# Moving the first norm and its transposes into the chunk pipeline of a fused sequence-mixing, attention and expert kernel

**Trace summary.** How to read it: one execution, slowest core, us unless ns; L and a number is a source line. 1 busy time by engine, 2 the same in 40 slices (tenths; PEclk the granted TensorE clock), 3 DMA queues, 4 the chain that set the end, 5 groups by cost and what they waited for, 6 DMA issues and landing times. The chain is left out here.

```text
span 2571.8 us, 51133 instructions
## 1 busy us (share of the span) xinstructions
PE 2154.0 (84%) x19173; PEld 963.6 (37%) x19174; DVE 1892.2 (74%) x2512; ACT 1469.3 (57%) x2047; POOL 657.3 (26%) x753
## 2 busy tenths in 40 slices
PE   3888746989999999999999999999885499999930
PEld 2444421222222222222222222222342399999820
DVE  7776524788889988998999999998774344444456
ACT  1344322567677777777777777888673233333335
POOL 4000015125535234222220000000054233333313
PEclk9899876799899999999999999999886699999965
DMA  2022234342523322411130000002154411111162
GB/s 86 28 72 83 83 84 78 55 102 100 127 99 120 83 71 90 103 62 61 50 78 29 28 17 28 1 29 69 53 180 172 162 50 49 49 49 49 39 203 76
DMA packets 103773, 196.03 MB, mean 76 GB/s; under 512 B 11552, under 2 KB 71456, under 8 KB 101408
## 3 DMA queue, kind: packets, MB, share of 16 engines
q1 hardware_dynamic: 79120, 99.64, 14.4%
q0 software_dynamic: 24464, 93.78, 10.6%
HBM read 91.67 MB, written 101.58 MB: 75 GB/s over the span
## 5 line engine op out<-in xcount | busy, mean ns | idle before, releaser
L1020 ACT ACTIVATE raw<-a_R 128x1024 f32<-128x1024 f32 (+3 forms) x1152 | 1090.2, 953 | 407.1 <-PE a_R L1266 380.2
L1083 DVE TENSOR_REDUCE a_mx<-a_R 128x2 f32<-128x1024 f32 (+1 forms) x1024 | 1188.9, 1204 | 155.7 <-PE a_R L1282 64.9
L1311 PE MATMUL a_O<-raw 128*17 128x256 f32 (+4 forms) x8960 | 702.6, 386 | 26.9 <-ACT raw L1020 17.9
L1282 PE MATMUL a_R<-raw,a_Q 48*128 48x512 f16 (+3 forms) x2304 | 439.3, 378 | 96.3 <-DMA raw<-v_d 30.5
L1266 PE MATMUL a_R<-a_Q,raw 49*128 49x512 f16 (+3 forms) x2304 | 440.7, 379 | 22.7 <-DVE a_mx L1083 16.3
L926 POOL TENSOR_SCALAR_AFFINE_SELECT raw<-raw 128x256 f32<-128x256 f32 x256 | 103.9, 406 | 1051.6 <-ACT raw L1020 1050.2
L1266 PEld LDWEIGHTS a_R<-a_Q,raw 49*128 49x128 f16 x2304 | 111.5, 93 | 497.4 <-issue 244.3
L1499 ACT ACTIVATE e_g<-e_H,k_tri 128x256 f32<-128x256 f32 x312 | 130.7, 470 | 265.1 <-PE e_H L1551 265.1
L1311 PEld LDWEIGHTS a_O<-raw 128*17 128x17 f32 x8960 | 152.3, 96 | 293.7 <-issue 227.5
L1282 PEld LDWEIGHTS a_R<-raw,a_Q 48*128 48x128 f16 x2304 | 112.0, 94 | 287.5 <-ACT raw L1020 163.1
L1551 PE MATMUL e_H<-e_xT,raw 128*128 128x256 f16 x1872 | 212.7, 274 | 6.1 <-DVE e_xT L1508 6.1
(11 more groups left out here) (219 smaller groups left out, 1677.3 us busy)
## 6 DMA issues: line engine op xcount, KB each, us to landing
places_d<-k_h POOLq DMA_DIRECT2D x45, 780.0 KB, 7.2
k_h<-in_w POOLq DMA_DIRECT2D x16, 1024.0 KB, 6.3
wt_d<-a_parts POOLq DMA_DIRECT2D x16, 1024.0 KB, 4.5
raw<-wt_d SPq DMA_DIRECT2D x16, 1024.0 KB, 16.6
e_x<-places_d SPq DMA_DIRECT2D x39, 260.0 KB, 2.8
qk_d<-f_parts SPq DMA_DIRECT2D x8, 1024.0 KB, 5.4
a_Q<-qk_d SPq DMA_DIRECT2D x48, 128.0 KB, 5.0
raw<-qk_d SPq DMA_DIRECT2D x48, 128.0 KB, 9.5
```

Source lines behind the costliest of these rows:

```text
L1020: act.activation(Pt[:, n % P_SLOTS, :, c0:], R[:, 2 * slot:2 * slot + 2, c0:], ACT.Exp, scale=HD ** -0.5 / (QK_SCALE * QK_SCALE)).then_inc ...
L1083: dve.tensor_reduce(row.rearrange("p (b a t) -> p b a t", b=2, a=2)[:, :, pr, t], R[:, 2 * slot:2 * slot + 2, 0:width], AX.X, ALU.max).the ...
L1282: mm = pe.matmul(R[:, 2 * slot + b, at:at + width], queries(q)[rows, pair, t * P:(t + 1) * P], Kt[rows, pair, kk * CHUNK:kk * CHUNK + widt ...
L1311: mm = pe.matmul(O[h * VW:h * VW + HD + 1, cols], V[:, kk * TPC + j, g * GROUP + h, :], Pt[:, (2 * step + h // 2) % P_SLOTS, h % 2, cols], ...
```

**Old kernel.**

| what | us or share |
|---|---|
| median of three runs | 2569.83 |
| the profiled execution, its own time | 2574.22 |
| span of its profile | 2571.8 |
| TensorE / VectorE / ScalarE / GpSimd busy in the span | 84% / 74% / 57% / 26% |
| last constants land, ScalarE's first work begins | 14.31 |
| eighth chunk of x: VectorE's last statistics begin | 23.41 |
| last store of the front is issued | 363.54 |
| first score matmul of attention | 393.19 |

**Reference program.**

```python
x = x + layernorm(attn(layernorm(x)))        # block 1, here called the front
    # attn(u): gate = sigmoid(conv7(u) + gate_b);  cand = tanh(conv7'(u) + cand_b)   depthwise, along rows
    #          h[t] = decay * h[t-1] + gate[t] * cand[t]
    #          y = h @ out_w.T + out_b + u
    #          out = y * rsqrt(mean(y*y) + eps) * norm_w
x = x + layernorm(ffn(layernorm(x)))         # block 2: attention of 16 heads, then 8 experts, 2 used per row
    # its q, k, v projections of layernorm(x) are also computed in the front
```

**Modification.** The whole-input part is taken apart. Statistics (`stats0`), the square root (`deviation0`) and the normalization (`apply0`) of a chunk become pieces three chunks ahead; its transposes (`transpose1`) and copies (`lifted`) pieces two chunks ahead. The statistics end in `bn_aggr` in place of the arithmetic over all tiles. Both transposes now use banks `T`, where the first alternated between `T` and `Q`. The waits for all of `uT` become waits for the chunks that are needed. Every loop over chunks in the front, GpSimd's too, is written out. The new lists, and the pieces:

```diff
-            for c in range(-1, 3):
-                step(c, c % 2)
-            with fori(1, CHUNKS // 2 - 1) as i:
-                for b in range(2):
-                    step(2 * i + (1 + b), 1 - b)
-            for c in range(CHUNKS - 1, CHUNKS + 2):
-                step(c, c % 2)
+            for c in range(-3, CHUNKS + 2):
+                for work, lag in pieces:
+                    if 0 <= c + lag < CHUNKS:
+                        work(c + lag, (c + lag) % 2)
...
+            def deviation0(c, b):
+                act.wait_ge(s["var0"], c + 1)
+                ge(act, s["rs0"], c - 1)
+                act.activation(sm0[:, 1, b], sm0[:, 0, b], ACT.Sqrt).then_inc(s["sd0"], 1)
+
+            def lifted(c, b):
+                for h in range(DH):
+                    act.wait_ge(s["tr1"], DH * c + (h + 1))
+                    act.copy(uT[:, h, c * CHUNK + PAD:(c + 1) * CHUNK + PAD], T[h][:, :]).then_inc(s["ut_done"], 1)
...
-            pipeline(act.Fori, (tanhs, 0), (turned, -2), (high, -2), (v_out, -2), (squares, -1), (normed, -1),
-                     (deviation, -1))
+            pipeline((tanhs, 0), (lifted, 2), (turned, -2), (high, -2), (v_out, -2), (squares, -1), (deviation0, 3),
+                     (normed, -1), (deviation, -1))
...
+            def stats0(c, b):
+                dve.wait_ge(x_loaded[b], 16 * (c // 2 + 1))
+                ge(dve, s["mv0"], TPC * (c - 1))
+                for t in range(TPC):
+                    dve.bn_stats(st0[:, b, t], X[:, c * TPC + t]).then_inc(s["st0"], 1)
+                pause(dve, s["st0"], TPC * (c + 1), s["passed"])
+                ge(dve, s["us_done"], TPC * (c - 1))
+                for t in range(TPC):
+                    dve.bn_aggr(mv0[:, b, t], st0[:, b, t]).then_inc(s["mv0"], 1)
+                dve.wait_ge(s["mv0"], TPC * (c + 1))
+                ge(dve, s["sd0"], c - 1)
+                dve.tensor_scalar(sm0[:, 0, b], mv0[:, b, :, 1], LN_EPS, None, ALU.add).then_inc(s["var0"], 1)
+
+            def apply0(c, b):
+                dve.wait_ge(s["sd0"], c + 1)
+                dve.reciprocal(sm0[:, 2, b], sm0[:, 1, b]).then_inc(s["rs0"], 1)
+                dve.wait_ge(s["rs0"], c + 1)
+                ge(dve, s["tr1"], DH * (c - 1))
+                ge(dve, s["ub_done"], c - 1)
+                for t in range(TPC):
+                    dve.tensor_scalar(us[:, b, t], X[:, c * TPC + t], mv0[:, b, t, 0:1], sm0[:, 2, b, t:t + 1],
+                                      ALU.subtract, ALU.mult).then_inc(s["us_done"], 1)
...
-            pipeline(dve.Fori, (scan, 0), (residue(0), -2), (taps_of(0, 1), 1), (residue(1), -2), (taps_of(2), 1),
-                     (residue(2), -2), (taps_of(3), 1), (residue(3), -2), (branch, -1), (taps_of(4), 1), (moments, -1),
-                     (variance, -1), (taps_of(5), 1), (scale, -1), (taps_of(6), 1), (moments2, -1), (norm2, -1))
+            pipeline((stats0, 3), (scan, 0), (residue(0), -2), (diagonals, 2), (taps_of(0, 1), 1), (residue(1), -2),
+                     (taps_of(2), 1), (residue(2), -2), (taps_of(3), 1), (residue(3), -2), (branch, -1), (taps_of(4), 1),
+                     (moments, -1), (variance, -1), (taps_of(5), 1), (scale, -1), (apply0, 3), (taps_of(6), 1),
+                     (moments2, -1), (norm2, -1))
...
-            def transpose1(c, i, b):
-                if not isinstance(i, int):
-                    pe.wait_ge(s["ut_done"], DH * (c - 1))
-                for mm in transposes(c, lambda t, h: us[:, b, t, h * P:(h + 1) * P], s["us_done"], (T, Q)[b]):
+            def transpose1(c, b):
+                ge(pe, s["u2T"], DH * (c - 4))
+                for mm in transposes(c, lambda t, h: us[:, b, t, h * P:(h + 1) * P], s["us_done"], T):
                     mm.then_inc(s["tr1"], 1)
...
             def stage2b(c, b):
                 ge(pe, s["u2T"], DH * c)
+                pe.wait_ge(s["ut_done"], DH * min(CHUNKS, c + 5))
                 for mm in transposes(c, lambda t, h: u2[:, t, h * P:(h + 1) * P], s["u2"], T):
                     mm.then_inc(s["tr2"], 1)
...
-            pipeline(pe.Fori, (stage1, 0), (stage2b, -2), (stage3, -2), (stage2, -1))
+            pipeline((stage1, 0), (transpose1, 2), (stage2b, -2), (stage3, -2), (stage2, -1))
```

More of the change, by code:

```diff
@@ L108, in front_phase @@
         uT = m.sb("uT", [P, DH, S + 2 * PAD])
[L109 to L112, removed]
+        st0 = m.sb("st0", [P, 2, TPC, 6])
+        mv0 = m.sb("mv0", [P, 2, TPC, 2])
+        sm0 = m.sb("sm0", [P, 3, 2, TPC])
         us = m.sb("us", [P, 2, TPC, D])
@@ L144, in front_phase @@
         s = {n: m.sem(n) for n in (
-            "passed x_even x_odd ident0 ident1 exp_done diag_done ones stats1 mom var1 sd1 rstd1 us_done tr1 "
+            "passed x_even x_odd ident0 ident1 exp_done diag_done ones st0 mv0 var0 sd0 rs0 us_done tr1 "
             "ut_done ub_done gate_conv tap tanh_g tanh_c gated scan proj y ssq z stz mvz a1 sdz a2 r x1 stx mvx "
@@ L160, in front_phase, with pipeline @@
         CONSTS = 16 * len(consts)
-        def pipeline(fori, *pieces):
-            def step(c, b):
+        def pipeline(*pieces):
+            for c in range(-3, CHUNKS + 2):
                 for work, lag in pieces:
[L167 to L170, removed]
-            for c in range(-1, 3):
-                step(c, c % 2)
-            with fori(1, CHUNKS // 2 - 1) as i:
-                for b in range(2):
-                    step(2 * i + (1 + b), 1 - b)
-            for c in range(CHUNKS - 1, CHUNKS + 2):
-                step(c, c % 2)
+                    if 0 <= c + lag < CHUNKS:
+                        work(c + lag, (c + lag) % 2)
         @block.sync
@@ L200, in stage3 @@
                              parts[:, :, :, :].rearrange("p s q n -> p (s q) n")).then_inc(s["qk_st"], 16)
-            pipeline(sp.Fori, (stage3, -2), (stage2, -1))
+            pipeline((stage3, -2), (stage2, -1))
             for n in ("x1_st", "u2_st", "v_st", "qk_st"):
@@ L216, in _ @@
             pool.wait_ge(queued["consts"], CONSTS)
[L217 to L222, removed]
+            for c in range(CHUNKS):
+                pool.wait_ge(s["us_done"], TPC * (c + 1))
+                pool.tensor_tensor(UB[:, c * TPC:(c + 1) * TPC, :], us[:, c % 2],
+                                   rows[:, 0].unsqueeze(1).broadcast_to([P, TPC, D]), ALU.add).then_inc(s["ub_done"], 1)
         @block.scalar
@@ L227, in _ @@
             act.activation(decay[:, 1], decay[:, 0], ACT.Exp).then_inc(s["exp_done"], 1)
-            act.wait_ge(s["var1"], 1)
-            act.activation(tmp[:, 3, :], tmp[:, 2, :], ACT.Sqrt).then_inc(s["sd1"], 1)
             act.mul(bias[:, 0], bias[:, 0], 0.5).then_inc(s["exp_done"], 1)
[L231 to L236, removed]
-            act.wait_ge(s["exp_done"], 2)
+            act.wait_ge(s["exp_done"], 2)
+            def deviation0(c, b):
[6 more added lines that the diff above has]
+                    act.copy(uT[:, h, c * CHUNK + PAD:(c + 1) * CHUNK + PAD], T[h][:, :]).then_inc(s["ut_done"], 1)
             def tanhs(c, b):
@@ L303, in _ @@
             dve.memset(hT[:, 1, :, CHUNK - 1:CHUNK], 0.0).then_inc(s["ones"], 1)
[L304 to L334, removed]
-                for t in range(TPC):
-                    if not isinstance(i, int):
[L337 to L351, removed]
+            def stats0(c, b):
+                dve.wait_ge(x_loaded[b], 16 * (c // 2 + 1))
+                ge(dve, s["mv0"], TPC * (c - 1))
+                for t in range(TPC):
+                    dve.bn_stats(st0[:, b, t], X[:, c * TPC + t]).then_inc(s["st0"], 1)
[6 more added lines that the diff above has]
+                dve.tensor_scalar(sm0[:, 0, b], mv0[:, b, :, 1], LN_EPS, None, ALU.add).then_inc(s["var0"], 1)
@@ new lines, in diagonals @@
+            def diagonals(c, b):
+                if c:
+                    return
+                dve.wait_ge(queued["consts"], CONSTS)
+                dve.wait_ge(s["ident1"], 1)
+                for h in range(DH):
+                    for k in range(TAPS):
+                        dve.tensor_scalar(diag[:, h, k], ident[:, :], taps[:, 0, h, k:k + 1], None, ALU.mult)\
+                           .then_inc(s["diag_done"], 1)
+                dve.wait_ge(s["ones"], 3)
+                dve.wait_ge(s["exp_done"], 2)
@@ L353, in conv @@
             def conv(c, ks):
                 for k in ks:
+                    if k in (0, PAD + 1):
+                        dve.wait_ge(s["ut_done"], DH * min(CHUNKS, c + 1 + (k > PAD)))
                     for h in range(DH):
@@ L386, in branch @@
             def branch(c, b):
+                dve.wait_ge(s["ub_done"], c + 1)
                 for j in range(2):
@@ L469, in transposes @@
                     yield mm
-            def transpose1(c, i, b):
-                if not isinstance(i, int):
-                    pe.wait_ge(s["ut_done"], DH * (c - 1))
-                for mm in transposes(c, lambda t, h: us[:, b, t, h * P:(h + 1) * P], s["us_done"], (T, Q)[b]):
```

(10 more changed lines are left out.)

**Effect.** Run time stayed within half a per cent, down by 0.37%.

The changed kernel took 2563.07 us (median of 11 runs, 2559.1 to 2567.92) beside 2573.2 us for the kernel before (11 runs, 2565.74 to 2580.21). The ratio is 0.9963, interval 0.9951 to 0.9975: 9.5 us less, between 6.4 and 12.6. In a second comparison it took 2561.3 us, ratio 0.9947 (0.9932 to 0.9962).

The account below looks back on a forecast made before the run. The front was taken as bound by VectorE's normalization before the pipeline, then by a ring of dependences with no engine full. Terms: -21.5 + 13 - 2.5 = -11 us, or 2559 us; range 2548 to 2570.

Parts of the forecast that it names:

- The earlier start: Front: without the wait for all of uT, the convolution starts near 28 us, about 28 sooner; third step's projection 21.5 sooner.
- loss while the pipeline fills: Start of the front's pipeline: transposes part stage 1 and VectorE's steps carry statistics and one normalization, taking back some lead.
- The price of the new pieces in a step: Front's pipeline, steps 2 to 5: normalization and ScalarE's copies lengthen the ring by 4.3 us a step, 13 over three steps.
- The normalization in the ring: Pipeline step: normalization before the last tap, ahead of u2, costs about 1.7 us with a reciprocal and gaps.
- ScalarE's copies of the transposes: Pipeline step: two copies precede those to u2T, and u2's transposes wait for them through shared banks T; 2.6 us.
- case for the other side: Front: GpSimd's adds beside VectorE's work and shared banks cost 9 to 10 us over five steps; about 2590 us; slower 0.07.
- Statistics in VectorE's wait for the tanh: Front's pipeline steps: the new statistics fit into the time VectorE waits for ScalarE's tanh; no cost was given.
- The loops: Front's chunk loops: writing them out may give a microsecond a step, 2 to 3 us in all.

**Why the prediction was right in its number and wrong in its sum.**

The forecast was 2559 us, 11 us less; measured were 9.5 and 13.6 us less in two comparisons, and the median of 2563.07 us lay in the range of 2548 to 2570. The sum behind it was not what happened: the number is right by luck.

**The main cause.** The gain is two parts of about the same size. The front by itself, with the rest of the program left out, went from 376.11 to 371.2 us: 4.9 us. Of these, 2.7 are what the moved norm leaves after its last step with new pieces; the other 2 arise in later steps, whose pieces are the same in both kernels, and why is not shown. The other part arises in the attention phase, whose work is the same. There ScalarE started an activation 0.28 us late (0.32 us after its wait, where 0.045 is the median) after every 128 instructions of its stream, 17 times in the kernel before and never in the changed one: 17 x 0.28 = 4.8 us. The change only moved ScalarE's later instructions, by 69 places as counted in the traces with every loop's body once. A wait stands before nearly every activation, so an odd shift puts the row on the waits. One idle instruction more in the kernel before took the row away but for its first place and gave 4.4 us (1.3 to 7.5); three more in the changed kernel put 18 activations on the row, and of its gain of 9.5 and 13.6 us 3.1 (0.8 to 5.4) were left. The forecast had nothing of this.

The Trainium skill, in "Runtime: NRT & Kernel Launch", section "Instruction fetch mechanics", says that an engine fetches its instructions in blocks of 256 while it executes and that crossing into the next block is mostly hidden. A row of late starts at a fixed distance in the stream fits a fetch, but the distance here was 128, and the delay was hidden only where it did not fall between a wait and its activation. That the fetch is the cause is argued, not shown.

**The earlier start.** Forecast: the convolution about 28 us sooner, and 21.5 us of that left at the third step's projection. Measured: 30.0 us (26.47 against 56.48), and 19.7 left (90.90 against 110.63). This step held, with a larger loss while the pipeline fills: 10.3 us in place of 6.5.

**The price of the new pieces in a step.** A step is a ring of waits from one projection to the next, and the norm's new pieces stand in it. Forecast: 4.3 us a step, 13 us over three steps. Measured: 5.7 a step, 17.2 in all. This is the term that was mis-sized: with 19.7 us gained at the start, 2.5 are left where the forecast had 8.5. The normalization in the ring cost 1.5 us (1.7 forecast), ScalarE's copies of the transposes, which share banks with the later ones, 2.1 (2.6 forecast): both about right. What was missing is GpSimd's add of the output bias, which the prediction put only into its case for the other side. It now runs beside the last pair of taps, and the pair takes 3.50 us in place of 1.41. With the add held back until later in the step, the pair took 1.41 again and the front by itself 364.72 us in place of 371.2. The kernel before already showed this price: while VectorE normalized the whole input there, 25 of its 32 operations took 0.40 to 0.41 us and the seven beside an add 2.46 to 2.54, so that some 14 us (an estimate, 7 x 2.1) of the 25.06 us that the forecast gave to the normalization were the adds'.

The Trainium skill, "SBUF — State Buffer", section "SBUF: two separate sides", says that VectorE and GpSimd share one pair of ports, held by one instruction at a time, and that a VectorE operation with two inputs from SBUF needs it too beside a GpSimd operation that reads SBUF. The trace agrees: the taps have two such inputs, the first of the pair, begun before the add, took 0.75 us as it does alone, and the second took 2.84 and finished only some 0.5 us after the add (158.69 + 2.79 = 161.48 against 158.53 + 3.50 = 162.03).

**Statistics in VectorE's wait for the tanh.** Forecast: they fit. They nearly did: in the changed kernel the scan's first operation starts at 169.27 us, right after the statistics' last (169.16), 0.40 us after the first of ScalarE's two gate tanhs ended; in the kernel before it followed that tanh by 0.14 us.

**The loops.** Forecast: 2 to 3 us from writing them out, for which it named no row. The kernel with the loops alone written out was 2.1 us ahead at the last projection, but the kernel before with one idle instruction more and all its loops ended its front as soon (last store at 361.4 us in both). So no gain by the loops in the front is shown. The total with the loops alone written out, 2563.53 us, is as low as that of the whole change, and more of it lies behind the front than one instruction's shift explains (0.9951 against 0.9983); the rest is open.

So the errors cancelled: the front gave 5 us and not 11, and the place of ScalarE's instructions, which nobody had aimed at, gave about as much again.

**What to carry to other kernels.**

A start-up part that is moved into a pipeline gives its time back where the pipeline is a ring of waits: add up what each new piece puts into the ring, a step at a time, and look at what an off-path engine will now run beside the engine that sets the pace. Before a gain of a few tenths of a per cent is put down to a change, look whether it arises in the part that was changed; a kernel cut down to that part, and a shift of the stream by one idle instruction, tell it from a chance of placement.

**What was not expected of the hardware.**

ScalarE's late starts: 0.28 us, 128 instructions apart, visible only between a wait that is over and its activation, 17 of them in a row in the attention phase of 1416 to 1419 us. One idle instruction at the head of ScalarE's stream moved the whole kernel by 4.4 us (1.3 to 7.5). And semaphore increments are not free on TensorE: 291 of them at the start, about 0.15 us each, ran until after 45 us and so delayed its first transposes from 29.78 to 45.70 us and the end of the front by 7 to 9 us.
